# A tree layer's products moved into the next batch's turn, and a convolution done one batch ahead

## What was changed

- The products of batch b (`tree_pe`) run in the third loop's turn of batch b + 1, in units of one 124 x 512 product at 15 named spots (`SPOTS`); at 12 of them they stand in place of a `pe_fill` (in the first turn the fills stay). ScalarE empties 44 of a batch's 48 units, with 8 scaled copies of 64 columns each, VectorE the other 4; GpSimd sums them through a ring of three buffers. The last batch's products run after the loop, with VectorE. Two banks of PSUM are kept for the products, and the turn's other channels have fewer.
- The convolution of batch b + 1 runs inside the scan stage of batch b; its x is loaded a batch earlier.
- The weights' DMAs go ahead of the selectors', and the selectors' copies signal in two steps.
- ScalarE takes five of the eight stages of the splitting of the experts' weights; GpSimd keeps three.

```diff
-        def conv_pe(pe, it):
-            A = chan("conv_turned", singles(0, 4))
-            pe.wait_ge(x_in, it * 64 + 64)
+        def conv_turn_pe(pe):
+            A = chan("conv_turned", singles(3, 6))
+            pe.wait_ge(x_in, batch[0] * 64 + 64)
             pe_turn(pe, A, x2tok, 2 * D, None)
             ps, w = A.put()
             pe.transpose(ps[:, 0:TAIL], xtail[:, :], P("ident")[0:TAIL, 0:TAIL]).then_inc(A.full, 1)
-            pe_fill(pe, 2.7)
-            pe.wait_ge(S("conv_pairs"), past("conv_pairs") + 2)
-            Y = chan("conv_out", singles(4, 8))
+
+        def conv_taps_pe(pe):
+            pe.wait_ge(S("conv_pairs"), past("conv_pairs") + 1)
+            Y = chan("conv_out", singles(6, 7))
             ps, w = Y.put()
             for j in range(TB):
                 for k, (o, _) in enumerate(PAIRS):
                     ins = pe.matmul(ps[0:P0, j * D:(j + 1) * D], xP[k][:, j * P0 + o:(j + 1) * P0 + o],
                                     P("tok_w", k * D, (k + 1) * D), start=(k == 0), stop=(k == len(PAIRS) - 1))
             ins.then_inc(Y.full, 1)
-
...
+        def for_next(stage, engine):
+
+            if batch[0] + 1 < NIT:
+                batch[0] += 1
+                stage(engine)
+                batch[0] -= 1
...
-            A = chan("a0_proj", singles(0, 4))
-            pe_fill(pe, 3.1)
+            A = chan("a0_proj", singles(0, 3))
+            for_next(conv_turn_pe, pe)
+            pe_fill(pe, 2.2)
...
+            for_next(conv_taps_pe, pe)
             pe.wait_ge(S("a0_split"), past("a0_split") + 1)
+            if batch[0] == 0:
+                pe.wait_ge(selectors_ready, 1)
...
-            act_norm(act, T, "a0", ACT.Silu)
+            act_table(act, ACT.Sqrt)
+            for_next(conv_act, act)
+            act.wait_ge(S("a0_var"), past("a0_var") + 1)
+            act.activation(st_std[:, 0:T], st_var[:, 0:T], ACT.Sqrt).then_inc(S("a0_std"), 1)
+            act_table(act, ACT.Silu)
...
+                n = 16 * batch[0] + k
+                if n // UPS_PIECES != 5:
+                    split_ups_act(act, n)
+                if k >= 11 and (n - 3) // UPS_PIECES == 5:
+                    split_ups_act(act, n - 3)
+            if batch[0] == 2:
+                for n in range(45, 48):
+                    split_ups_act(act, n)
...
             dve_norm(dve, of_batch(h_all), xn[:, :, :], T, D, 1e-5, "a0").then_inc(S("a0_normed"), 1)
+            for_next(conv_pairs_dve, dve)
             dve.wait_ge(S("a0_u"), past("a0_u") + 1)
             dve_split(dve, A0["u"][:, :], [z[:, :] for z in Hb], F[9][:, :]).then_inc(S("a0_split"), 1)
+            for_next(conv_out_dve, dve)
             dve.wait_ge(S("a0_BC"), past("a0_BC") + 1)
...
+        BY_ACT = (0, 2, 3, 5, 6)
...
+        UNITS2 = 8 * T
+        SPOTS = dict(f1_n=2, f1_lead=5, f1_max=4, f1_rows=2, f1_place=2, f1_probs=2, f1_n2=3, f1_rt=5, f1_w96=4,
+                     a2_n=2, a2_parts=6, a2_rows=1, f2_n=3, f2_path=6, f2_end=1)
+        BY_DVE = ("f1_place", "f1_probs")
+        assert sum(SPOTS.values()) == UNITS2
+
+        def units_of(spot, only=None):
+
+            names = list(SPOTS)
+            a = sum(SPOTS[n] for n in names[:names.index(spot)])
+            span = range(a, a + SPOTS[spot])
+            return span if only is None else [span[i] for i in only if i < len(span)]
+
+        def tree_pe(pe, b, k):
+            t, m = divmod(k, 8)
+            g = UNITS2 * b + k
+            if g == 0:
+                pe.wait_ge(w2_in, 32)
+            if g >= 2:
+                pe.wait_ge(S(f"f2_free{g % 2}"), g // 2)
+            ps, (upper, lower) = TREE_BANKS[g % 2], NODE[b % 2]
+            pe.matmul(ps[0:P0, :], upper[:, tcols(t)], W2N[:, 0, 512 * m:512 * m + 512], start=True, stop=False)
+            pe.matmul(ps[0:P0, :], lower[0:127, tcols(t)], W2N[0:127, 1, 512 * m:512 * m + 512],
+                      start=False, stop=True).then_inc(S("f2_full"), 1)
+
+        def tree_ready(eng, g):
+            eng.wait_ge(S("f2_full"), g + 1)
+            if g >= 3:
+                eng.wait_ge(S("f2_added"), g - 2)
+
+        def tree_act(act, b, k):
+            t, m = divmod(k, 8)
+            g = UNITS2 * b + k
+            tree_ready(act, g)
+            for d in range(8):
+                ins = act.activation(RING[g % 3][:, d, :], TREE_BANKS[g % 2][0:P0, d * D:(d + 1) * D], ACT.Identity,
+                                     scale=TREE_X[b % 2][:, t, 8 * m + d:8 * m + d + 1])
+            act.drain().then_inc(S(f"f2_free{g % 2}"), 1)
+
+        def tree_dve(dve, b, k):
+            t, m = divmod(k, 8)
+            g = UNITS2 * b + k
+            tree_ready(dve, g)
+            dve.tensor_tensor(RING[g % 3], TREE_BANKS[g % 2][0:P0, :].rearrange("p (d o) -> p d o", o=D),
+                              bc(TREE_X[b % 2][:, t, 8 * m:8 * m + 8], D), ALU.mult).then_inc(S(f"f2_free{g % 2}"), 1)
+
+        def side_pe(pe, spot, us=0, bank=7, only=None):
+
+            if batch[0] == 0:
+                if us:
+                    pe_fill(pe, us, bank)
+                return
+            for k in units_of(spot, only):
+                tree_pe(pe, batch[0] - 1, k)
+
+        def side_act(act, spot):
+            if batch[0] > 0 and spot not in BY_DVE:
+                for k in units_of(spot):
+                    tree_act(act, batch[0] - 1, k)
+
...
+        def tree_add_dve(dve, b):
+            if b < 0:
+                return
+            dve.wait_ge(S("f2_summed"), T * (b + 1))
+            hb = h_all[:, b * T:(b + 1) * T, :]
+            dve.tensor_tensor(hb, hb, tree_y[:, :, :], ALU.add)
+            dve.drain().then_inc(S("f2_taken"), 1)
+
+        def tree_pool(pool, b):
+            for k in range(UNITS2):
+                t, m = divmod(k, 8)
+                g = UNITS2 * b + k
+                pool.wait_ge(S(f"f2_free{g % 2}"), g // 2 + 1)
+                flat = RING[g % 3].rearrange("p a n -> p (a n)")
+                if m == 1:
+                    pool.tensor_tensor(part_sum, RING[(g - 1) % 3].rearrange("p a n -> p (a n)"), flat,
+                                       ALU.add).then_inc(S("f2_added"), 2)
+                if m > 1:
+                    pool.tensor_tensor(part_sum, part_sum, flat, ALU.add).then_inc(S("f2_added"), 1)
+                pool.drain()
+                if m == 7:
+                    for n in (256, 128):
+                        pool.tensor_tensor(part_sum[:, 0:n], part_sum[:, 0:n], part_sum[:, n:2 * n], ALU.add)
+                        pool.drain()
+                    if t == 0 and b > 0:
+                        pool.wait_ge(S("f2_taken"), b)
+                        pool.drain()
+                    pool.tensor_tensor(tree_y[:, t, :], part_sum[:, 0:D], part_sum[:, D:2 * D], ALU.add)\
+                        .then_inc(S("f2_summed"), 1)
+
...
-            pe_fill(pe, 6.6, 0)
-            straight(pe_stack(pe, "f1", 2, lambda s: None, (pairs(4, 8), pairs(2, 4)), natural))
+            side_pe(pe, "f1_lead", 6.6)
+            straight(pe_stack(pe, "f1", 2, lambda s: None, (pairs(4, 6) + pairs(0, 2), pairs(2, 4)), natural))
             pe.wait_ge(S("f1_vtok"), past("f1_vtok") + 1)
-            straight(attend_pe(pe, "f1", 1, 8, natural, True))
...
-            pe_fill(pe, 2.5)
+            side_pe(pe, "f1_n2", 2.5)
             pe_turn(pe, H, x2tok, 128, "f1_n2")
             pe.wait_ge(S("f1_x2T"), past("f1_x2T") + 1)
             pe_tokens(pe, chan("f1_rt", singles(2, 4)), [(F[0][0:D, :], P("f1_rt"))], 8)
-            pe_fill(pe, 6.6)
+            side_pe(pe, "f1_rt", 6.6)
             pe_turn(pe, H, W96, 96, "f1_w96")
-            pe_fill(pe, 7.0)
+            side_pe(pe, "f1_w96", 7.0)
             pe.wait_ge(S("f1_xsplit"), past("f1_xsplit") + 1)
...
-            straight(act_stack(act, "f1", 2, fill, natural))
+            straight(act_stack(act, "f1", 2, fill, natural, side_act))
             act_table(act, ACT.Exp)
+            side_act(act, "f1_max")
+            side_act(act, "f1_rows")
             straight(attend_act(act, "f1", 1, natural))
             H = chan("f1_turn", None)
             act_empty(act, H, F[8], D, signal="f1_yT")
             act_norm(act, T, "f1_m")
+            side_act(act, "f1_n2")
             act_empty(act, H, F[0], 128, scale=P("f1_ln2"), signal="f1_x2T")
             act_softmax(act, lg2[:, :, 0:8], "f1_ps")
             act_table(act, ACT.Silu)
+            side_act(act, "f1_rt")
             act_empty(act, H, F[1], 96, signal="f1_w96T")
+            side_act(act, "f1_w96")
             experts_act(act, "f1e", KT1, ACT.Silu, None)
 
...
-            pe_fill(pe, 3.0, 0)
+            if batch[0] > 0:
+                CY = chan("f1e_y", None)
+                pe.wait_ge(CY.free, CY.n_put)
+            side_pe(pe, "a2_n", 3.0, 0)
...
-            pe_fill(pe, 8.2)
+            side_pe(pe, "a2_parts", 8.2)
             pe.wait_ge(S("a2_parts"), past("a2_parts") + 1)
-            SA = chan("a2_score", pairs(2, 8))
```

(169 more changed lines are left out.)

87 lines of the change are left out of this document (28 added, 59 removed).

## The computation

```python
h = _L0_tok_ref(x, L0_tok_weight, L0_tok_bias)             # 8 taps at 0,1,3,7,15,31,63,127
h = h + _L0_attn_ref(_layernorm(h, axis=-1), ...)          # scan
...
h = h + _L1_ffn_ref(_layernorm(h, axis=-1), ...)           # attention, 8 experts (top 2)
h = h + _L2_attn_ref(_layernorm(h, axis=-1), ...)
h = h + _L2_ffn_ref(_layernorm(h, axis=-1), ...)           # the tree
h = h + _L3_attn_ref(_layernorm(h, axis=-1), ...)
h = h + _L3_ffn_ref(_layernorm(h, axis=-1), ...)

def _L2_ffn_ref(x, w1s, b1s, w2s, b2s):
    ...
    for _ in range(DEPTH + 1):                             # DEPTH = 7, 255 nodes
        all_nodes.append(current)
        score = jnp.einsum('td,td->t', flat_x, w1s[current]) + b1s[current]
        all_logits.append(score)
        choice = ((jnp.sign(score) + 1.0) / 2.0).astype(jnp.int32)
        current = current * 2 + choice + 1
    path_weights = gelu(abs(stack(all_logits)))
    for i in range(DEPTH + 1):
        t_i = jnp.einsum('td,tdo->to', flat_x, w2s[all_nodes[i]]) + b2s[all_nodes[i]]
        out = out + t_i * path_weights[:, i][:, None]
    ...
```

## Where the time went without the edit

| | before |
|---|---|
| time, median of 3 (lowest to highest) | 3327.47 us (3314.8 to 3335.84) |
| profiled execution, its own time | 3335.09 us |
| its span | 3333.2 us |
| PE busy | 2895.0 us (87%) |
| PEld busy | 1910.1 us (57%) |
| DVE busy | 1922.1 us (58%) |
| ACT busy | 1139.5 us (34%) |
| POOL busy | 598.5 us (18%) |

### Its profile

How to read it: one execution, slowest core, us unless ns; L and a number is a source line. 1 busy time by engine, 2 the same in 40 slices (tenths; PEclk the granted TensorE clock), 3 DMA queues, 4 the chain that set the end, 5 groups by cost and what they waited for, 6 DMA issues and landing times.

```text
span 3333.2 us, 53899 instructions
## 1 busy us (share of the span) xinstructions
PE 2895.0 (87%) x22181; PEld 1910.1 (57%) x22181; DVE 1922.1 (58%) x3352; ACT 1139.5 (34%) x1769; POOL 598.5 (18%) x383
## 2 busy tenths in 40 slices
PE   7888788888887888899989989998999888797888
PEld 4555354554554646676466557646854565564656
DVE  5666772753735724454454464335634877859595
ACT  3333215335244152332032113203211546455453
POOL 3343500000000000000500320050014323305041
PEclk9989858688786898799989989898989999989999
DMA  3000000000000000000000000000000000000000
GB/s 136 6 6 1 1 2 1 1 2 1 1 2 1 1 2 1 28 26 1 0 2 1 1 1 2 1 0 1 2 1 1 1 1 3 1 4 1 4 1 3
DMA packets 11086, 20.73 MB, mean 6 GB/s; under 512 B 9449, under 2 KB 9689, under 8 KB 9945
## 3 DMA queue, kind: packets, MB, share of 16 engines
q1 hardware_dynamic: 10840, 17.29, 1.4%
HBM read 16.17 MB, written 0.76 MB: 5 GB/s over the span
## 4 chain that ended last, share of the span: by engine, by line
PE 49%; DVE 23%; DVEq 8%; issue 7%; ACT 4%; POOL 3%; PEldq 2%; ACTq 1%; PEld 1%; DMA 1%; POOLq 1%; SPq 0%
PE psum L406 9%; PE psum L2017 5%; PE psum L2018 5%; DVEq L2302 5%; DVE mx L986 4%; PE psum L426 4%; DVE SCB L2303 4%; PE psum L941 3%; PE psum L926 3%; PE psum L445 3%; PE psum L884 2%; PE psum L1650 1%; PE psum L417 1%; PE psum L798 1%; ACT FB L433 1%
## 5 line engine op out<-in xcount | busy, mean ns | idle before, releaser
L406 PE MATMUL psum<-identb 128*128 128x128 bf16 x9457 | 634.2, 236 | 45.0 <-DVEq L2258 14.4
L406 PEld LDWEIGHTS psum<-identb 128*128 128x128 bf16 x9457 | 612.2, 107 | 81.6 <-issue 38.3
L2080 POOL TENSOR_TENSOR FB<-FB 124x2048 f32<-124x2048 f32 (+4 forms) x60 | 111.6, 1860 | 1944.1 <-DVEq L2066 1937.3
L2243 POOL TENSOR_TENSOR SCB<-SCB,FB 128x744 f32<-128x744 f32 x128 | 226.3, 1768 | 494.7 <-DVE SCB L2303 465.7
L986 DVE TENSOR_REDUCE mx<-psum 124x2 f32<-124x248 f32 (+2 forms) x360 | 252.6, 755 | 42.6 <-PE psum L891 26.7
L973 ACT ACTIVATE SCB<-psum 124x744 f32<-124x744 f32 x360 | 215.7, 651 | 93.8 <-PE psum L929 71.7
L392 ACT ACT_TABLE_LOAD x85 | 109.1, 1283 | 398.3 <-DVEq L2388 293.5
L884 PE MATMUL psum<-FB 96*124 96x124 bf16 (+2 forms) x720 | 199.9, 361 | 51.2 <-DVE mx L986 40.9
L2303 DVE TENSOR_TENSOR_SCAN SCB<-SCB,psum 128x743 f32<-128x743 f32 x128 | 217.8, 1702 | 10.4 <-issue 0.9
L2150 PE MATMUL psum<-SCB,weights 128*128 128x372 f32 x512 | 184.5, 482 | 16.0 <-POOL SCB L2243 16.0
L2017 PE MATMUL psum<-tree_w,FB 128*124 128x512 f32 x384 | 196.5, 592 | 0.0
(11 more groups left out here) (441 smaller groups left out, 5058.3 us busy)
## 6 DMA issues: line engine op xcount, KB each, us to landing
weights<-pack_dram SPq DMA_DIRECT2D x3, 1497.0 KB, 17.9
tree_w<-selectors_dram SPq DMA_DIRECT2D x1, 2048.0 KB, 10.4
tree_w<-w2s_dram SPq DMA_DIRECT2D x1, 2048.0 KB
tree_w<-w2s_dram SPq DMA_DIRECT2D x1, 2032.0 KB
tree_w<-ups_dram SPq DMA_DIRECT2D x1, 1920.0 KB, 11.8
vtok<-x_dram SPq DMA_DIRECT2D x8, 186.0 KB
tree_w<-selectors_dram SPq DMA_DIRECT2D x1, 960.0 KB, 6.0
weights<-pack_dram SPq DMA_DIRECT2D x1, 790.0 KB, 4.1
```

Of the source, the lines that this page charges most:

```text
L406: pe.matmul(PS[:, bank, 384:512], identb[:, :], identb[:, :], start=True, stop=True)
L2243: pool.tensor_tensor(RC[k % 2], RS[k % 2], CS[k % 2], ALU.mult).then_inc(S(f"a3{dn}_read"), 1)
```

## On the chip

Faster: a run takes 2.7% less time than it did.

The changed kernel takes 3237.56 us (3228.42 to 3249.17) where the kernel before takes 3331.65 us: a ratio of 0.9728 with a 95% interval of 0.9678 to 0.9777, so 2.7% or 94 us faster. The prediction had 245 us.

A forecast was written before the change was run, and what follows sets the result against it. It took TensorE's fp32 products, alone for 92.2 us a batch in the third loop, as the bound there. Savings of 210, 22 and 13 us gave 3327 - 245 = 3082, rounded to 3085 us; 3030 to 3165 us eight times in ten.

The forecast's parts named there:

- 245 us: Whole kernel: total saving forecast, 210 us in the third loop, 22 us in the first and 13 us more.
- the 277 us: Third loop: three of four batches lose their 92.2 us stretch of TensorE products alone, 3 x 92.2 = 277 us.
- I count 22 us a turn as delay: Third loop: moved products lengthen the next turn by 22 us, so 3 x (92 - 22) = 210 us saved.
- ScalarE's 91 us of emptying: Third loop: ScalarE empties 44 units with eight copies each, at most 2.1 us a unit, some 91 us a turn.
- 58 us of fills: Third loop: fills taken out name the places where TensorE waited; by their arguments they add up to 58 us.
- 8 us under the score maxima: Third loop: four of the moved units, 8 us, stand under the score maxima.
- the 258 ns: ScalarE's emptying: time of a copy of 128 columns, used to bound a unit at 2.1 us.
- The first loop was to give 35 us: First loop: 22 us from the moved convolution, plus an estimated 13 us from splitting pieces and selectors.
- the three convolutions: First loop: the convolution stands on the chain for 13.4 us; three of these go.
- 18 us of delay: First loop: about 6 us come back in each of the first three turns from the next batch's convolution.
- 13 us of gain from the splitting and the selectors: Splitting pieces of 1.49 us on GpSimd, partly on the chain, and selectors behind the weights: estimated 13 us.
- The rival: Third loop: in-order queues put ScalarE's emptying on the chain, 100 us a turn; first loop gives nothing; about 3350 us; no separate chance.

## Afterwards

### Why the prediction was right about the direction and wrong about the size

**The main cause.** The kernel became 2.7% faster (94 us) because three of the four 92-us stretches, in which TensorE multiplied by the tree's matrices with nothing beside it, are gone, and 36 us came from the first loop. It did not become 245 us faster because each of the three turns that took up a batch's 48 products grew from about 209 to 278 to 287 us: 73 us a turn came back on average, about 220 of the 277 us. With the products put back into their own turn alone the kernel took 3285.93 us, 0.9906 of the kernel before that ran beside it where the whole change took 0.9728, so the move itself is worth 1.8%, 59 us.

**The step that failed** is "I count 22 us a turn as delay": 73 us were measured. It set ScalarE's 91 us of emptying against 58 us of fills that the products replaced, 8 us under the score maxima, and ScalarE's free time (busy 62.7 of 209 us). The sizes of the parts were fair: ScalarE's copies took 218 ns apiece, 77 us a turn, less than the 258 ns and 91 us allowed. That bound held by luck: it came from a single copy of 128 columns, and a single one of 64 columns took 327 ns; only their overlap brought them under it. What was not counted is where the pieces stand and what they replace:

- *ScalarE runs its program in order.* The units lie ahead of the turn's own copies and activations. At the end of the tree layer its Gelu, which ScalarE computes, was held about 10 us behind six units while VectorE waited 13.06 us and TensorE 6.77 us. With one copy in place of eight a unit, and TensorE's work the same, a turn fell by 27 us to 256 us and the kernel to 3158.07 us; the Gelu was still held 5.4 us. In the first such turn 7 of its 26 us were TensorE's idle time and 18 shorter matmuls, at a granted clock of 0.93 for 0.87, so the share of the queue and that of the clock are not parted. The free time of an engine over a whole turn said nothing of these places.
- *The fills did work.* They were counted as free room, but they also kept TensorE's granted clock up: 0.91 before, 0.85 to 0.87 with the units, since TensorE now sat idle where it waited (43 us of a turn, before 22 us). The first turn with units had 74 us at the lower of the clock's two levels (1.2 and 2.4 GHz), for 38 us before. The turn's own matmuls took 133.8 us for 123.6 us, and a unit that followed a wait took up to 3.8 us for 1.9 us. With fills put into those idle places alone the kernel took 3196.04 us, 14 us a turn less in the profiled execution, at a granted clock of 0.94 in the first of these turns. The Trainium skill's page "TensorE: Matmul & The Clock Gate", section "What's actually happening", says that the slow clock is the default and that activity lifts it; this trace agrees, with those 0.87 and 0.94 of the same turn without and with fills put back. Halving the products on top of the single copies gave nothing (3155.37 us): the clock fell to 0.81, the own matmuls took 144.2 us in place of 121.6, and TensorE sat idle for 18 us more.
- *GpSimd's sums slow VectorE.* An instruction of 0.99 us took 2.10 us beside an addition of 512 columns, and VectorE was 8 to 9 us busier a turn than with additions of 64 columns. Those took 4 us off a turn on average, and the time (3223.68 us) can't be told from the change's. The Trainium skill's "GPSIMD Engine Reference", section "1. Specifications", has the two engines share their way into SBUF and contend when VectorE reads two inputs there; the trace agrees for this instruction, by 1.11 us.

With the three treated at once a turn was 245 us and the kernel 3126.25 us, so they cover 38 of the 51 us by which a turn cost more than the 22 us foreseen. The other 13, and the 22, are by this account TensorE's own queue: 100 us of products stood where 64 us of fills had been. No run shows that; the halved products, which left TensorE without fills, gave no time back, and half the products with fills was not tried.

**What held.** Taking out three stretches of 92 us did happen: the last batch's stretch still takes 90.20 us and the others are gone. The first loop was to give 35 us and gave 36: the batches that start with their convolution done are 6 to 18 us shorter, the first is 7 us longer, and the start is 6 us earlier. Between the end of a scan and the next batch's first norm 40 us are gone, as forecast for the three convolutions, and all the rest came to 4 us more, where 18 us of delay less 13 us of gain from the splitting and the selectors were forecast; no run takes these two apart, so that they fit may be luck. The rival, ScalarE's whole emptying on the chain for 100 us a turn and a slower kernel, named one of the causes and priced it too high: ScalarE's eight copies were worth 27 us a turn, and all causes together 69 to 78 us, which is nearer to its 100 than to 22.

**Open.** The second loop's code is the same and took 10.6 us less in the profiled execution, at a granted clock of 0.80 for 0.78; the fourth took 4 us more, counted from its first projection. No run was made on these.

### What to carry to other kernels

Room for moved work is not an engine's idle share nor the sum of the waits: price each place by what stands behind the inserted piece in every in-order queue that it passes (here TensorE, ScalarE, GpSimd), and put a step that the chain needs ahead of the pieces (which was not tried here). When filling matmuls are replaced by real ones that wait for another engine, keep fills for the waits that remain; here 21 us of them a turn bought 14 us. A piece that is as long on its second engine as on its first (1.74 us on ScalarE, 1.72 us on TensorE) leaves no slack to recover in; with 0.60 us on ScalarE a turn was 27 us shorter.

### What the runs showed of the hardware

A scaled copy of 64 columns from PSUM took 327 ns by itself, but eight of them came to 1.74 us, so they followed each other at (1.74 - 0.33) / 7 = 0.20 us; one copy of 512 columns took 0.60 us. A VectorE instruction beside a GpSimd addition of 1.27 us grew by nearly the length of the addition (0.99 to 2.10 us). And less work for TensorE was no faster: 54.3 in place of 94.2 us of products a turn left the turn at 254 us for 252 us, with the granted clock down from 0.93 to 0.81.
